# Adding the output bias of a graph network on VectorE instead of on TensorE

**Profiler page.** One profiled execution on the slowest core, in us unless ns is written; L12 is line 12 of the kernel. 1 busy time (PEld: TensorE's weight loads), 2 busy tenths in 40 slices (PEclk: granted clock), 3 DMA queues, 4 the chain that ended last, 5 costly groups with the idle time before them and its releaser, 6 DMA issues. The chain is left out here.

```text
span 2784.2 us, 67248 instructions
## 1 busy us (share of the span) xinstructions
PE 2658.7 (95%) x17970; PEld 2546.9 (91%) x17970; DVE 1791.8 (64%) x5033; ACT 1661.3 (60%) x3411; POOL 1528.6 (55%) x2767
## 2 busy tenths in 40 slices
PE   8999999998989999999998999999999899999997
PEld 7888888888979999999998999999999788888886
DVE  6555555554347777777775666666666577777775
ACT  2332322222336666666665666666666588888887
POOL 4655556661025555555553666666665466676764
PEclk9999999999989999999999999999999999999998
DMA  5555555555658888888886888888888699999997
GB/s 190 191 187 186 187 186 186 187 186 193 243 199 298 295 303 294 294 298 293 297 297 215 274 269 275 268 268 272 269 270 267 211 312 316 313 312 306 319 309 235
DMA packets 293039, 714.84 MB, mean 257 GB/s; under 512 B 53315, under 2 KB 73231, under 8 KB 292991
## 3 DMA queue, kind: packets, MB, share of 16 engines
q1 hardware_dynamic: 248991, 637.19, 65.0%
q0 software_dynamic: 44000, 77.07, 10.9%
HBM read 379.57 MB, written 360.64 MB: 266 GB/s over the span
## 5 line engine op out<-in xcount | busy, mean ns | idle before, releaser
L728 POOL DMA_INDIRECT gath<-t_tab,idx x786 | 828.0, 1053 | 475.0 <-POOL inv L724 228.2
L759 DVE TENSOR_TENSOR v_buf<-ps,in_buf 128x768 f32<-128x768 f32 x393 | 376.1, 957 | 484.5 <-PE ps L936 353.3
L351 PE MATMUL ps<-w_hi,hT_hi 128*128 128x256 f32 x2358 | 679.2, 288 | 0.0
L351 PE MATMUL ps<-w_hi,hT_lo 128*128 128x256 f32 x2358 | 661.4, 280 | 0.0
L351 PE MATMUL ps<-w_lo,hT_hi 128*128 128x256 f32 x2358 | 660.8, 280 | 0.0
L383 PE MATMUL ps<-hT_hi,w_lo 128*128 128x384 f32 x1572 | 530.2, 337 | 0.0
L383 PE MATMUL ps<-hT_hi,w_hi 128*128 128x384 f32 x1572 | 529.8, 337 | 0.0
L383 PE MATMUL ps<-hT_lo,w_hi 128*128 128x384 f32 x1572 | 529.3, 337 | 0.0
L858 ACT ACTIVATE p_out<-ps,bias_c 128x384 f32<-128x384 f32 x524 | 276.2, 577 | 325.1 <-PE ps L383 325.1
L351 PEld LDWEIGHTS ps<-w_hi,hT_hi 128*128 128x128 f32 x2358 | 446.7, 189 | 2.4 <-issue 0.2
L351 PEld LDWEIGHTS ps<-w_lo,hT_hi 128*128 128x128 f32 x2358 | 447.0, 190 | 0.0
(11 more groups left out here) (135 smaller groups left out, 4860.7 us busy)
## 6 DMA issues: line engine op xcount, KB each, us to landing
t_tab<-t_out SPq DMA_DIRECT2D x393, 384.0 KB, 4.5
p_tab<-p_out SPq DMA_DIRECT2D x393, 384.0 KB, 3.8
in_buf<-p_tab SPq DMA_DIRECT2D x393, 384.0 KB, 5.1
in_buf<-in_x SPq DMA_DIRECT2D x130, 384.0 KB
x_buf<-in_x SPq DMA_DIRECT2D x130, 384.0 KB
out<-p_out SPq DMA_DIRECT2D x130, 384.0 KB
lo_rows<-lo_tab SPq DMA_DIRECT2D x131, 128.0 KB, 4.9
gath<-t_tab,idx POOLq DMA_INDIRECT x786, 6.0
```

The lines of the kernel that those rows point to most:

```text
L351: last = nc.tensor.matmul(out, h[:, q, c, j * P:(j + 1) * P], w[layer][:, c, D:WIDE], start=n == 0, stop=n == 3 * C - 1)
L728: nc.gpsimd.indirect_dma_start(out=m.gath[:, HALVES * s + h, :], out_offset=None, in_=m.t_tab[self.layer - 1][:, :], in_offset=bass.Indire ...
L759: self.nc.vector.tensor_tensor(m.v_buf[:, q, :].rearrange("p (c n) -> p c n", c=C), m.ps[:, bank:bank + C, 0:GROUP], m.in_buf[:, q, :].rea ...
```

**Old kernel.**

| what | value |
|---|---|
| time, median of 3 (range) | 2784.14 us (2778.39 to 2784.31) |
| the profiled execution's own time, its span | 2786.12 us, 2784.2 us |
| busy share of the span: TensorE, VectorE, ScalarE, GpSimd | 95%, 64%, 60%, 55% |
| groups of the last pass between 2230 and 2740 us | 116 |
| the five operations on the parts of b_out in the setup (VectorE) | from 8.30 to 10.10 us |

**Reference program.**

```python
h = x @ W_in + b_in
deg = maximum(segment_sum(ones, dst, n), 1.0)[:, None]
for l in range(3):
    agg = segment_sum(h[src], dst, n) / deg
    h = relu(agg @ W_agg[l] + h @ W_self[l] + b_hid[l])
y = x + h @ W_out + b_out
out = (y - mean(y)) / sqrt(var(y) + 1e-5)
```

**Change tried.** The bias matmuls and the preparation of their operands are gone. The setup loads b_out three times, spread over all partitions, into `bo_rows`. In the last pass VectorE adds `bo_rows` to `x_buf` in place, one operation of 128x768 a group, between `make_pick` and `make_v`; the residual waits for that addition, and the addition for the load of x.

```diff
 # setup, SyncE
-            sp.wait_ge(parts_s, 1)
-            sp.dma_start(m.bo_f[0:3, :], m.bo_parts[0:1, :, :].bitcast(F32)).then_inc(bo3_s, 16)
-            sp.wait_ge(bo3_s, 16)
+            for j in range(TPG):
+                sp.dma_start(m.bo_rows[:, j, :], m.b_out.rearrange("(o n) -> o n", o=1).partition_broadcast(P)
+                             ).then_inc(bo_s, 16)
+            sp.wait_ge(bo_s, 16 * TPG)
...
 # setup, VectorE
-            v.tensor_copy(m.ones_r[:, :], m.ones_f[:, :])
...
-            link(v.tensor_copy(m.bo_parts[0:1, 0, :], m.bo_row[0:1, :]))
-            link(v.tensor_tensor(m.bo_rest[0:1, 0, :], m.bo_row[0:1, :], m.bo_parts[0:1, 0, :].bitcast(F32), ALU.subtract))
-            link(v.tensor_copy(m.bo_parts[0:1, 1, :], m.bo_rest[0:1, 0, :]))
-            link(v.tensor_tensor(m.bo_rest[0:1, 1, :], m.bo_rest[0:1, 0, :], m.bo_parts[0:1, 1, :].bitcast(F32),
-                                 ALU.subtract))
-            v.tensor_copy(m.bo_parts[0:1, 2, :], m.bo_rest[0:1, 1, :]).then_inc(parts_s, 1)
...
-            dve.wait_ge(bo3_s, 16)
-            for t in range(2):
-                v.tensor_copy(m.bo_3[:, t, :], m.bo_f[:, :])
...
 def last_product(nc, m, q, bank):
-    for b, width in ((0, 2 * D), (1, D)):
-        nc.tensor.matmul(m.ps[:, bank + b, 0:width], m.ones_r[:, :],
-                         m.bo_3[:, :, :].rearrange("p t d -> p (t d)")[:, 0:width], start=True, stop=False,
-                         skip_group_check=True)
...
-                                    start=False, stop=c == C - 1, skip_group_check=True)
+                                    start=c == 0, stop=c == C - 1)
...
 # last pass, VectorE
+            def add_bias(i, r):
+
+                if place := at(i, r, -1):
+                    g, q = place.g, place.q
+                    wait(dve, x_in[q], row_loads(m, place))
+                    v.tensor_tensor(m.x_buf[:, q, :], m.x_buf[:, q, :],
+                                    m.bo_rows[:, :, :].rearrange("p j d -> p (j d)"), ALU.add).then_inc(bias_added, 1)
+
             def residual(i, r):
                 if place := at(i, r, -1):
                     g, q, s = place.g, place.q, place.q4
-                    wait(dve, x_in[q], row_loads(m, place))
+                    wait(dve, bias_added, g + 1)
...
             def step(i, r):
                 make_pick(i, r)
+                add_bias(i, r)
                 if place := at(i, r, 1):
                     a.make_v(dve, place, V)
                 residual(i, r)
```

More of the change, by code:

```diff
@@ L165, in prepare_constants_and_weights @@
         const_s, dve_s, act_s, pe_s = sem("constants"), sem("dve"), sem("act"), sem("pe")
-        parts_s, bo3_s, pads_s = sem("b_out_parts"), sem("b_out_3"), sem("edge_pads")
+        bo_s, pads_s = sem("b_out_rows"), sem("edge_pads")
         bin_s, win_t_s, bias0_s, late_s = sem("b_in_spread"), sem("w_in_transposed"), sem("bias0"), sem("late_rows")
@@ L233, in _ @@
             g.memset(m.eps[:, :], EPS).then_inc(const_s, 1)
-            g.memset(m.bo_f[:, :], 0.0).then_inc(const_s, 1)
             g.memset(m.tab_a[:, :], 0.0).then_inc(zeros_s, 1)
@@ L263, in _ @@
             v.tensor_copy(m.winT[:, :, :].rearrange("p c n -> p (c n)"), m.ps[:, 0, :]).then_inc(win_t_s, 1)
-            dve.wait_ge(const_s, 9)
+            dve.wait_ge(const_s, 8)
             v.tensor_copy(m.iota_h[:, :], m.iota_i[:, :])
@@ L975, in last_pass @@
         root_done, scale_done, dve_s = sem("root_done"), sem("scale_done"), sem("dve")
-        act_normed, pool_normed = sem("act_normed"), sem("pool_normed")
+        act_normed, pool_normed, bias_added = sem("act_normed"), sem("pool_normed"), sem("bias_added")
         block = ctx.enter_context(nc.Block())
@@ L1464, in build_program @@
         m.before_f = sb("before_f", [P, P], F32)
-        m.ones_r = sb("ones_r", [P, P], F32R)
         m.w_f = [sb(f"w_f{l}", [P, C, WIDE], F32) for l in range(LAYERS)]
@@ L1475, in build_program @@
         m.bin_row = sb("bin_row", [1, D], F32)
[L1476 to L1479, removed]
+        m.bo_rows = sb("bo_rows", [P, TPG, D], F32)
         m.bin_c = sb("bin_c", [P, C], F32)
```

**Estimate beforehand.** The prediction took the last pass to be bound by a loop of load, v_buf, residual operations and next loads. It summed 2784 + 16 (delays) - 10 (lighter TensorE 8, setup 2) = 2790 us, range 2760 to 2822.

**After the run.** New time over old: 1.0179, so slower.

The kernel after takes 2832.49 us (median of 4, 2831.31 to 2833.32) against 2783.99 us before (median of 4): a ratio of 1.0179, with a 95% interval of 1.0161 to 1.0196. That is 48.5 us slower. The ratios in this document are those on record; they differ a little from the quotient of the two medians. The profiled execution has a span of 2831.5 us, 47.3 us more than before.

A forecast was written before the change was run, and what follows sets the result against it.

The forecast's parts named there:

- the loop of load, v_buf, residual and next load: Last pass: load lands, v_buf, three residual operations, then the next loads are issued; taken to set the 4.40 us group.
- The addition hides in the wait for in_buf: Last pass, VectorE: in the 77 groups that wait for in_buf, the 0.96 us addition should mostly hide in that wait.
- 16 us for the groups where the addition could not hide: Last pass, the other 39 groups: the addition delays v_buf and next loads; an eighth counted, 131 x 0.96 / 8.
- 10 us of credits: Subtracted from the forecast: some 8 us from the lighter TensorE in the last pass and 2 us from the shorter setup.
- Eight us back from a lighter TensorE: Last pass: two bias matmuls leave TensorE, 0.48 us a group, 63 us of work; some 8 us credited.
- the faster outcome: Last pass: TensorE's 98% is the real limit, VectorE's wait absorbs the addition; 29 us less, 2755 us; chance of faster 0.35.
- Two us back in the setup: Setup before the passes: it becomes shorter with the change, credited as 2 us.

**Why the direction was right and the size was not.**

The prediction was 2790 us, slower, within 2760 to 2822 us. The kernel is slower, but at 2832.49 us it lies above the range: 48.5 us lost where 6 were forecast. That the direction came out right is luck: the forecast was slower by delays in VectorE's loop, and most of the loss came by GpSimd, which had no term in the sum.

**The main cause was not in the sum.** VectorE's addition reads both operands from SBUF, and GpSimd's instructions that meet it are held up. GpSimd's p_out operation, which normalises a third of a group's rows, took 0.55 to 0.57 us away from the addition and 1.29 to 1.44 us beside it (2300 to 2500 us); the gathers went from a mean of 1.03 to 1.11 us. With the bias moved to PSUM and everything else left as it was, p_out took 0.56 us, the gathers 1.03 us, and the kernel 2789.9 us in place of 2832.5 us, 42.6 us less. It was 9.3 us slower than the kernel before, which took 2780.58 us in the same runs, where it had taken 2783.99 us beside the changed kernel. So 39 to 43 of the 48.5 us are the hold on GpSimd. The Trainium skill, page "SBUF — State Buffer", section "Who interferes with whom", says: "A DVE instruction with two SBUF inputs contends with a GpSimd instruction that reads SBUF, not with one that only writes it". By that rule p_out, which reads y_buf, is held; the trace agrees, with 1.29 to 1.44 us beside the addition. By another rule of the Trainium skill, on the same page "SBUF — State Buffer" in the same section "Who interferes with whom", a VectorE instruction with at most one SBUF input, outside the modes that use two ports, does not contend with GpSimd; the traces agree, with 49 gathers of 1.01 to 1.06 us that started during the PSUM form of the addition, and 26 p_out operations of 0.55 to 0.57 us beside VectorE's v_buf operation, which has one operand in PSUM.

**The step that failed: which engine has no slack.** I took the pass to be set by the loop of load, v_buf, residual and next load, and looked at TensorE, the DMA engines and VectorE. GpSimd, busy 70% of the stretch, was left out without a reason, and so was any effect of the addition on it. Its idle time was its own: 0.87 us a group between its copies and the first gather, 0.30 us between the gathers. Its row of work took 4.24 us where a group took 4.40 us, so it had 0.16 us to spare. An operation of 0.50 us added to GpSimd alone, in the kernel before, made the kernel 45.0 us slower. The change lengthened GpSimd's work by (0.972 - 0.56) + (2 x 1.108 - 1.05 - 1.01) = 0.57 us a group, to 4.81 us, and a group then took 510/106 = 4.81 us. Over 131 groups 4.81 - 4.40 us make 54 us; from the first gather of the pass to the last the measured time grew by 50.8 us (568.4 to 619.2 us), and the end behind the last gather became 3.9 us shorter.

**The addition hides in the wait for in_buf: right.** VectorE's wait for in_buf fell from 98.1 us (2230 to 2740 us) to 0.6 us in the kernel after, but a slower pass shortens that wait too: with the 0.50 us operation added on GpSimd, and nothing on VectorE, it was 24.0 us (2280 to 2720 us). The plainer sign is the kernel with the bias in PSUM, where the wait was 2.5 us in the same 440 us while a group took 4.47 us, little more than before. I charged 16 us for the groups where the addition could not hide; with GpSimd undisturbed the change cost 2789.9 - 2780.6 = 9.3 us, the two copies into PSUM included. That this is near the 6 us forecast is luck as well: too large a charge of 16 us met 10 us of credits that did not come. VectorE was then busy 89 to 94% of the four stretches of 50 us that begin at 2300, 2400, 2500 and 2600 us. That this remainder comes from VectorE's fullness is argued and was not tried. The mechanism was real, and it was the smaller part.

**Eight us back from a lighter TensorE: wrong.** With the bias matmuls taken away and nothing added, so that b_out was left out, the kernel took 2780.47 us against 2780.58 us, ratio 0.9999 (0.9989 to 1.0009). TensorE read 98% busy, but few waits ended on it: v_buf waited 8.5 us for it between 2230 and 2740 us, and 98.1 us for the load of in_buf. Without the bias matmuls TensorE itself waited, for t_out (20.9 us in 440 us) and for v_buf (7.4 us). This also rules out the faster outcome that I had named, in which TensorE was the limit. Adding the operation and keeping the matmuls took 2833.87 us, the whole loss.

**Two us back in the setup: wrong, and small.** The five operations on b_out did go, but the three spread loads of b_out take 6.2 us to land, other waits took the place of the operations, and the first instruction of VectorE in the next stage starts at 19.08 us where it started at 18.16 us.

**What to carry to other kernels.**

Before work is moved to an engine with free time, ask which other engine shares something with it, and whether that one is nearly serial. An engine's slack is read from its own timeline, from one occurrence of an instruction to the next in a group where it waits for nobody, and not from its busy share: 70% busy was 4.24 of 4.40 us here. When an elementwise operation on VectorE must run beside a loaded GpSimd, try an operand that does not change in a free PSUM bank; here the operation was as long (946 ns), and the gathers that started beside it took 1.01 to 1.06 us, as without it.

**What the runs showed of the hardware.**

The hold is large beside the operation that it hits. The addition takes 0.94 us and made a 0.56 us operation up to 0.88 us longer, nearly its whole length. The operation that is held need not be the later one: between 2300 and 2500 us 11 of the 21 held p_out operations had begun 0.2 us ahead of the addition, by the profile's start times, which are rough on GpSimd. They took 1.43 to 1.44 us all the same, and the addition beside them 0.94 to 0.95 us.

The issue of an indirect gather on GpSimd was held as well: from 2300 to 2500 us in the kernel after, the 19 gathers that started while the addition ran, and went on beside v_buf, took 1.19 to 1.50 us; the others, among them ten that were under way when the addition began, took 1.01 to 1.06 us. It was not v_buf that held them: in the kernel before, 49 gathers between 2230 and 2740 us started with at least 0.3 us of v_buf still to run and took 1.01 to 1.05 us. The same Trainium skill page and section, "SBUF — State Buffer", "Who interferes with whom", gives it as inferred that descriptor generation on GpSimd needs the write side of the shared pair, and that this is why a tensor_tensor was not seen to stall a DMA; here the instruction that issues the gather was held by one, and the measurement decides. That instruction also reads its indices from SBUF; which of its parts was held, no run here tells apart. With the operand in PSUM the gathers took 1035 ns, as before.

A smaller hold was there before the change: between 2230 and 2740 us 21 of the 115 p_out operations took 0.64 to 0.81 us, and each of them overlapped pick_f, a TENSOR_SCALAR of VectorE on 128x192. This is why the mean of p_out before was 0.585 us and not 0.56 us.
